# A step table for attention with half units: normalisation, projection, latents, maxima and V products at other places

## The chip, the cores and the metric

One core of one Trainium2 chip. The metric is the device time of one execution in microseconds (us). A measurement of the kernel before is the median of its runs; the profile is one further execution.

## The reference

Sixteen batches of 256 tokens with 128 channels pass four layers, each added to its input:

```python
x = x + attn_a(_layernorm(x))   # 16 heads of 8, causal over 256 tokens, Wqkv / Wproj
x = x + ffn(_layernorm(x))      # latent attention (RoPE, causal over 256) and 4 experts
x = x + attn_b(_layernorm(x))   # state-space mixer
x = x + ffn(_layernorm(x))
```

Attention, in the first layer and in both ffn layers, is softmax(q k^T / sqrt(8)) v for 16 heads. In `attn_a` q, k and v come from one product with Wqkv and are laid out anew by a reshape; in `ffn` (F layers) q is x Wq, and k and v are made from a latent of 64 channels that is normalised; q and k get RoPE. The matrix products of scores need float32 accuracy, so q and k are split into three bf16 parts each (hi, mid, lo).

## The kernel before

`program` runs the layers "AFSF". Attention is a software pipeline over batches, written as a table. One **slot** starts one batch (batch c) and works at the same time on batches c-1 to c-4. Each step of a batch has a time tau in **units**; twelve units are a slot. `attention_slot` (defined beside `batch_steps`) takes, for the batch d slots back, all steps with `tau // UNITS == d`, and sorts all of them by (`tau % UNITS`, place of the phase in `PHASES`). Every engine (PE, DVE, ACT, POOL, and SP for DMAs) walks this one list and issues its own part of each step, in order, so the table is the order of each engine's queue. Where a text says "at 4" this is `tau % 12`. Nothing is timed: an engine waits on semaphores, and the table decides only what stands before what. Inside the loops of `attention` a slot is unrolled three times.

The steps of a batch, with the lines that they issue:
- `stats` (L294, L298 on DVE): mean and variance; on POOL `rstd_chain`, two steps in the first attention, seven (L418 to L438) in F layers. `norm` (L306, in F layers also L310, DVE): normalises into XN. `T` (L573, PE): transposes XN into bank 6; ACT copies it to HT (L488 / L493).
- `proj`, first attention: eight products (L589); ACT (L500) and DVE (L318) evacuate two banks to QKVG, ACT writes it to DRAM (`act_a_out`, L761). `a_in` (L771, SP) reads it back, laid out anew, into RT. `order_v` (L463, POOL) copies v to VT; `kv` (L599, PE) transposes it.
- `proj`, F layers: latents (L606) and q (L611) on PE; statistics of the latents (L340, L344) and RoPE of q (L326, L331) on DVE; their root (L445, L448) on POOL. `latnorm` (L351, DVE), `latT` (L620 PE, L508 ACT), `kv` (L629, L633 PE): k with RoPE on DVE, and v. `v` (L522, ACT) copies v into VP.
- `hi0`/`hi1` (L532, ACT), `split0`/`split1` (L364, L367 DVE; L455 POOL): the bf16 parts of q (0) and k (1). With the split SP writes the parts to DRAM (L778); `pack00`, `pack10` and so on (first digit q or k, second the half of the heads) read them back into q_tile (L790) and k_tile (L795, three DMAs), each after the parts' writes have landed.
- `s`, units 0 to 11 (tau 18 to 29): scores with queries on partitions, mask product (L646 or L653) and products with the heads (L650 or L656), in two banks in turn; `dve_max` (L382, L385) takes the maxima, and a unit of scores waits for the maxima of the unit two before it. `j = u % 3`: units with j < 2 hold two heads, units with j = 2 four half heads.
- `max` (L472 to L481, POOL) splits the maxima, `max_T` (L688, PE) transposes them, ACT copies them (L538) and sends them to q_tile by DMA (L541); scores with keys on partitions need this row.
- `st`, units 0 to 11 (tau 35 to 46): scores with keys on partitions, again two banks; `act_exp` (L548) makes PR, a ring of six. `st` of unit u waits for the exponential of unit u-2.
- `pv` (L714, PE), every third unit: V products of four heads from three units of PR, which frees three places of the ring. Then `y_copy` (L555 ACT), `y_turn` (L725 PE), `y` (L392, L395 DVE), `y_T` (L732 PE, L566 ACT), `project` (L740, L742 PE; L403 DVE adds to x).

So one slot of PE's queue has 24 score units, four sets of V products (batches c-3 and c-4) and one each of the other steps. In the table before (columns are units), the first attention has `T` and `proj` at 2 and 3, `hi0`, `order_v` and `split0` at 11, `hi1` and `split1` at 0 and V products at 0, 3, 6, 9; the F layers `T` 4, `proj` 5, `latnorm` 7, `kv` 10. The st units of the next batch begin at 11, its s units at 6. Steps with the same number go in the order of `PHASES`: st, y_copy, max_T, prelude, s, max, y_turn, pv, y, y_T, project.

Of the kernel before, what the change touches and what calls it, by code (L numbers as in the profile page):

```python
# [26 lines left out]
NB, T, C = 16, 256, 128  # L27
# [131 lines left out]
def program(nc, x_in, w, out, layers="AFSF"):  # L159
    with ExitStack() as ctx:  # L160
# [619 lines left out]
        def sp_pack(sp, b, op, half):  # L780
# [11 lines left out]
            else:  # L792
                src = k_dram[b.m].rearrange("d i h t -> (d i) (h t)")[:, cols]
                for i in range(3):
# [1 line left out]
                                 src).then_inc(qk_packed[b.m][half], 16)  # L796

        PHASES = ("st", "y_copy", "max_T", "prelude", "s", "max", "y_turn", "pv", "y", "y_T", "project")
        PRELUDE = {"M": {"stats": 0, "norm": 3, "T": 4, "proj": 5, "hi0": 6, "split0": 7, "latnorm": 7,
                         "pack00": 8, "latT": 8, "kv": 10, "hi1": 11, "split1": 11, "pack10": 12, "pack01": 12, "pack11": 12,  # L800
                         "v": 14},
                   "A": {"stats": 0, "norm": 1, "T": 2, "proj": 3, "a_in": 9, "order_v": 11, "hi0": 11,
                         "split0": 11, "pack00": 12, "kv": 12, "hi1": 12, "split1": 12, "pack10": 13, "pack01": 13,
                         "pack11": 13, "v": 14}}
        S_AT, EX, PV_LAG = 18, 35, 2

        def batch_steps(kind):

            steps = [(tau, "prelude", step, 0) for step, tau in PRELUDE[kind].items()]
            steps += [(S_AT + u, "s", "s", u) for u in range(UNITS)]  # L810
            steps += [(EX + u, "st", "st", u) for u in range(UNITS)]
            steps += [(EX + PV_LAG + u, "pv", "pv", u) for u in range(UNITS)]
            last_s, last_pv = S_AT + UNITS - 1, EX + PV_LAG + UNITS - 1
            steps += [(last_s, "max", "max", 0), (last_s + 3, "max_T", "max_T", 0)]
            steps += [(last_pv + 1, "y_copy", "y_copy", 0), (last_pv + 2, "y_turn", "y_turn", 0),
                      (last_pv + 2, "y", "y", 0), (last_pv + 3, "y_T", "y_T", 0),
                      (last_pv + 5, "project", "project", 0)]
            return steps

        STEPS = {kind: batch_steps(kind) for kind in "AM"}  # L820

        def attention_slot(at):
# [898 lines left out]
```

## Time and profile before

| | us |
|---|---|
| median of 3 runs (lowest to highest) | 1995.29 (1988.42 to 2000.63) |
| the profiled execution, its own time | 1994.11 |
| span of its records | 1992.3 |
| PE busy / DVE / ACT / POOL, share of the span | 87% / 60% / 33% / 29% |
| mean granted clock of TensorE, share of full speed | 0.896 |
| first attention, to the first transposition of the F layer | 0 to 385 |
| first F layer: attention to its last projection, then experts | 385 to 736, to about 998 |
| mixer | to about 1350 |
| second F layer: attention, then experts | to 1723, to the end |

The span runs from the first to the last instruction; the time of the execution has 1.8 us more around it. PE is TensorE's matmuls, PEld its weight loads, DVE VectorE, ACT ScalarE, POOL GpSimd, SP the queue that issues DMAs (SPq, ACTq: the issues themselves). The granted clock is 1.00 at full speed and 0.50 at the lower level. In a timeline, [x <- y] is idle time before the instruction and what ended it.

### The profile page before, as it was taken

How to read it: one execution, taken by the hardware profiler on the slowest of the kernel's cores; microseconds unless marked ns; L12 is line 12 of the kernel's file. 1: busy time of each engine (PE TensorE's matmuls, PEld its weight loads, DVE VectorE, ACT ScalarE, POOL GpSimd, SP SyncE). 2: the span in 40 equal slices, each digit the busy share in tenths (PEclk: the TensorE clock that was granted, in tenths of full speed). 3: DMA queues.
4: the chain of work that ended last, by engine and by line, in shares of the span. 5: the costliest groups of instructions: out<-in, count | busy, mean ns of one | idle time of the engine just before them, and what ended most of it. 6: DMA issues, size and time to landing. Idle time of an engine off the chain costs nothing. (4 is left out here: it accounts for less than half of the span.)

```text
span 1992.3 us, 39305 instructions
## 1 busy us (share of the span) xinstructions
PE 1734.2 (87%) x12560; PEld 1176.3 (59%) x12560; DVE 1188.6 (60%) x2841; ACT 665.4 (33%) x1330; POOL 571.7 (29%) x1075
## 2 busy tenths in 40 slices
PE   2687888899999979999979888983899999799999
PEld 1455555566666646766745655662566666467766
DVE  3555555677777724344358888872677777344442
ACT  1244444445455542122112222220255455321121
POOL 3111111232322202222145555544232322122221
PEclk9688888999999989999967787675699999799999
DMA  5433343332322300000000000001233322000000
GB/s 166 117 99 99 108 111 105 99 88 79 88 80 83 87 8 1 1 0 0 0 0 1 0 0 0 0 0 32 77 86 81 85 80 79 1 6 11 5 11 11
DMA packets 105513, 98.93 MB, mean 50 GB/s; under 512 B 41241, under 2 KB 90137, under 8 KB 105148
## 3 DMA queue, kind: packets, MB, share of 16 engines
q1 hardware_dynamic: 75820, 90.08, 16.2%
q10 hardware_dynamic: 29584, 7.47, 1.8%
q8 instruction: 59, 0.97, 0.2%
q14 instruction: 50, 0.41, 0.1%
HBM read 69.06 MB, written 27.26 MB: 48 GB/s over the span
## 5 line engine op out<-in xcount | busy, mean ns | idle before, releaser
L548 ACT ACTIVATE PR<-bank 128x512 f32<-128x512 f32 x576 | 341.6, 596 | 373.9 <-PE bank L650 239.0
L382 DVE TENSOR_REDUCE NM<-bank 128x2 f32<-128x512 f32 x384 | 257.7, 684 | 56.5 <-PE bank L650 55.1
L646 PE MATMUL bank<-w_c_masks,w_c_identb 128*128 128x256 bf16 x768 | 219.0, 285 | 32.4 <-DMA q_tile<-NMT 22.6
L1066 PE MATMUL bank<-w_e_w,q_tile 128*128 128x128 f32 x2048 | 245.7, 278 | 0.0
L1066 PEld LDWEIGHTS bank<-w_e_w,q_tile 128*128 128x128 f32 x2048 | 233.5, 192 | 14.5 <-issue 14.5
L1041 PE MATMUL bank<-HT,w_e_w 128*128 128x512 f32 x512 | 233.2, 604 | 0.0
L1053 ACT ACTIVATE q_tile<-bank,w_e_b 128x512 f32<-128x512 f32 x128 | 87.9, 687 | 384.6 <-PE bank L1041 384.6
L1089 POOL TENSOR_TENSOR X<-X,YE 128x512 f32 (+1 forms) x64 | 81.0, 1266 | 372.7 <-DVE YE L1078 372.7
L1078 DVE TENSOR_TENSOR YE<-bank,OH 128x512 f32<-128x512 f32 x64 | 44.3, 692 | 221.4 <-PE bank L1066 221.4
L714 PE MATMUL bank<-PR,VP 128*32 128x256 f32 (+1 forms) x3072 | 169.8, 340 | 1.4 <-ACT PR L548 1.4
L653 PE MATMUL bank<-w_c_masks,w_c_identb 128*128 128x512 bf16 x384 | 154.1, 401 | 18.3 <-DVE NM L382 18.3
L1041 PEld LDWEIGHTS bank<-HT,w_e_w 128*128 128x128 f32 x512 | 95.4, 194 | 102.0 <-issue 102.0
L385 DVE TENSOR_REDUCE NM<-bank 128x4 f32<-128x512 f32 x192 | 132.5, 690 | 37.3 <-PE bank L656 30.6
L650 PE MATMUL bank<-k_tile,q_tile 72*128 72x256 bf16 x768 | 154.7, 284 | 0.0
L650 PE MATMUL bank<-q_tile,k_tile 75*128 75x256 bf16 x768 | 152.8, 281 | 0.0
L455 POOL TENSOR_TENSOR parts<-rest,parts 128x256 bf16<-128x256 f32 x96 | 64.2, 669 | 274.6 <-DVE parts L367 273.2
L1051 DVE TENSOR_SCALAR q_tile<-bank,w_e_b 128x512 f32<-128x512 f32 x128 | 94.8, 748 | 67.5 <-PE bank L1041 67.5
L714 PEld LDWEIGHTS bank<-PR,VP 128*32 128x32 f32 x3072 | 81.6, 111 | 78.7 <-issue 42.0
L646 PEld LDWEIGHTS bank<-w_c_masks,w_c_identb 128*128 128x128 bf16 x768 | 77.2, 100 | 60.2 <-DMA q_tile<-NMT 21.7
L573 PE MATMUL bank<-w_c_ident,XN 128*128 128x128 f32 x96 | 23.7, 333 | 100.4 <-DVE XN L306 83.5
L650 PEld LDWEIGHTS bank<-k_tile,q_tile 72*128 72x128 bf16 x768 | 78.6, 102 | 11.8 <-issue 1.5
L650 PEld LDWEIGHTS bank<-q_tile,k_tile 75*128 75x128 bf16 x768 | 78.1, 102 | 10.2
(185 smaller groups left out, 2892.9 us busy)
## 6 DMA issues: line engine op xcount, KB each, us to landing
q_tile<-q_dram SPq DMA_DIRECT2D x96, 288.0 KB
k_tile<-k_dram SPq DMA_DIRECT2D x288, 96.0 KB
q_dram<-parts SPq DMA_DIRECT2D x144, 64.0 KB, 2.0
k_dram<-parts SPq DMA_DIRECT2D x144, 64.0 KB, 2.0
a_dram<-QKVG ACTq DMA_DIRECT2D x16, 384.0 KB, 4.9
RT<-a_dram SPq DMA_DIRECT2D x48, 128.0 KB, 2.6
w_e_w<-e_w SPq DMA_DIRECT2D x2, 1024.0 KB, 5.9
out<-X SPq DMA_DIRECT2D x8, 256.0 KB, 2.3
```

The costliest lines, as they stand in the source:

```text
L382: dve.tensor_reduce(NM[:, b.m, h:h + 3:2, 1], src[:, :].rearrange("p (h k) -> p h k", h=2), AX.X, ALU.max, negate=True).then_inc(S["score_ ...
L385: dve.tensor_reduce(NM[:, b.m, head(q, 0):head(q, 0) + 7:2, 0], src[:, :].rearrange("p (h k) -> p h k", h=4), AX.X, ALU.max, negate=True). ...
L548: act.activation(PR[:, u % PR_RING, :], bank[ST_BANK[u % 2]][:, :], ACT.Exp, scale=SCALE).then_inc(S["exps_done"], 1)
L646: pe.matmul(dst[:, :].rearrange("p (h t) -> p h t", h=2)[:, :, full * P:(full + 1) * P], identb[:, :], mask[:, 0:2, :], start=True, stop=F ...
L650: mm = pe.matmul(dst[:, i * T:(i + 1) * T], lhs[:, h, full * P:(full + 1) * P], rhs[:, h, :], start=False, stop=(i == 1), skip_group_check ...
L653: pe.matmul(dst[:, :].rearrange("p (h t) -> p h t", h=4), identb[:, :], mask, start=True, stop=False, skip_group_check=True)
L714: mm = pe.matmul(bank[YACC_BANK][rows, end - cols:end], VP[b.m][:, place:place + V_WIDTH], PR[:, v % PR_RING, at:at + cols], start=(q == 0 ...
L1041: pe.matmul(bank[HID_BANK[c % 4]][:, :], W["e_w1"][:, c * P:(c + 1) * P], HT[:, b.m, :], start=True, stop=True).then_inc(S["hid_ready"], 1)
L1051: eng.tensor_scalar(dst, src, bias, 0.0, ALU.add, ALU.max).then_inc(S["hid_dve"], 1)
L1053: eng.activation(dst, src, ACT.Relu, bias=bias).then_inc(S["hid_act"], 1)
L1066: mm = pe.matmul(dst[:, t * P:(t + 1) * P], HID[e % 2][:, i, t * P:(t + 1) * P], W["e_w2"][:, c * P:(c + 1) * P], start=False, stop=(i == ...
L1089: pool.tensor_tensor(X[:, e_cols(b)], X[:, e_cols(b)], YE[:, e % 2, :], ALU.add).then_inc(S["ye_added"], 1)
```

## The change

Only numbers of the table change. Steps can now stand at half units. `pack01`, `hi1` and others change places too; the order of phases, all instructions, buffers and semaphores stay.

```diff
-        PRELUDE = {"M": {"stats": 0, "norm": 3, "T": 4, "proj": 5, "hi0": 6, "split0": 7, "latnorm": 7,
-                         "pack00": 8, "latT": 8, "kv": 10, "hi1": 11, "split1": 11, "pack10": 12, "pack01": 12, "pack11": 12,
-                         "v": 14},
-                   "A": {"stats": 0, "norm": 1, "T": 2, "proj": 3, "a_in": 9, "order_v": 11, "hi0": 11,
-                         "split0": 11, "pack00": 12, "kv": 12, "hi1": 12, "split1": 12, "pack10": 13, "pack01": 13,
-                         "pack11": 13, "v": 14}}
-        S_AT, EX, PV_LAG = 18, 35, 2
+        PRELUDE = {"M": {"stats": 0, "norm": 3.5, "T": 4.5, "proj": 5.5, "latnorm": 6, "hi0": 7.5, "split0": 7.5,
+                         "latT": 7.5, "pack00": 8.5, "kv": 9.5, "hi1": 10, "split1": 10.5, "pack10": 10.5,
+                         "pack11": 10.5, "pack01": 13, "v": 15},
+                   "A": {"stats": 0, "norm": 2, "T": 4, "proj": 4.5, "a_in": 8.5, "order_v": 10.5, "hi0": 10.5,
+                         "split0": 11, "hi1": 12.5, "pack00": 13.5, "kv": 13.5, "split1": 13.5, "pack01": 13.5,
+                         "pack10": 14.5, "pack11": 14.5, "v": 14.5}}
+        S_AT, EX, PV_LAG = 18, 35, 3
...
-            steps += [(last_s, "max", "max", 0), (last_s + 3, "max_T", "max_T", 0)]
-            steps += [(last_pv + 1, "y_copy", "y_copy", 0), (last_pv + 2, "y_turn", "y_turn", 0),
-                      (last_pv + 2, "y", "y", 0), (last_pv + 3, "y_T", "y_T", 0),
-                      (last_pv + 5, "project", "project", 0)]
+            steps += [(last_s, "max", "max", 0), (last_s + 2.0, "max_T", "max_T", 0)]
+            steps += [(last_pv + 0.5, "y_copy", "y_copy", 0), (last_pv + 2.0, "y_turn", "y_turn", 0),
+                      (last_pv + 2.0, "y", "y", 0), (last_pv + 3.0, "y_T", "y_T", 0),
+                      (last_pv + 4.0, "project", "project", 0)]
```

Key "A" is the first attention, "M" the F layers. `last_pv` itself grows by one with PV_LAG, so y_copy goes from 49 to 49.5, y_turn and y from 50 to 51, y_T from 51 to 52, and project stays at 53. V products stand at 1, 4, 7 and 10, each behind st and s of that unit. `max_T` goes from 8 to 7. In the new order of DVE's queue `stats` of the first attention stands before `split1` of the batch before; in ACT's queue `hi0` stands before the exponential of st(0).

## Rows read from the trace of the kernel before

**Rows 1.** windows: engines busy (instructions), clock, DMA; first attention, both F layers
```profile
105.00:384.60 279.60, 233.23 (x2162) 158.19 (x2162) 158.60 (x329) 125.95 (x268) 44.51 (x113) 0.90 0.40 105
384.60:676.70 292.10, 273.32 (x2753) 189.18 (x2753) 223.87 (x556) 147.71 (x316) 85.80 (x225) 1.00 0.31 84
1430.20:1664.00 233.80, 216.78 (x2197) 149.83 (x2194) 178.38 (x443) 118.76 (x253) 68.93 (x180) 1.00 0.30 83
```
**Rows 2.** PE's waits in the first F layer's attention: us in total, times, longest
```profile
PE bank L573 <- DVE XN L306: 8.6, 15, 0.7
PE bank L653 <- DVE NM L382: 8.2, 15, 0.6
```
**Rows 3.** PE's waits, second F layer's attention, 1430 to 1664 us
```profile
PE bank L573 <- DVE XN L306: 7.5, 12, 1.0
PE bank L653 <- DVE NM L382: 6.7, 12, 0.6
```
**Rows 4.** PE's waits in the first attention, 105 to 384.6 us
```profile
PE bank L573 <- DVE XN L306: 26.3, 12, 3.1
PE bank L646 <- DMA q_tile<-NMT: 14.9, 12, 2.2
PE bank L646 <- DMA k_tile<-k_dram: 5.5, 3, 2.1
```
**Rows 5.** timeline, two slots of the first attention: start, us, engine [idle]
```profile
281.36 0.40 POOL L463 COPY VT<-RT 128x256 f32<-128x256 f32 x1 [3.71 <-DMA RT<-a_dram]
284.00 0.41 ACT L532 ACTIVATE parts<-RT 128x256 bf16<-128x256 f32 x1
289.70 0.69 PE L573 MATMUL bank<-w_c_ident,XN 128*128 128x128 f32 x2 [2.99 <-DVE XN L306]
```
**Rows 6.** windows of the first attention behind two of PE's waits, with PE's clock
```profile
290.00:296.00 6.00, 6.00 (x23) 4.19 (x22) 1.73 (x4) 2.16 (x4) 0.00 (x0) 0.50 0.43 126
354.20:357.00 2.80, 2.80 (x21) 1.68 (x22) 1.95 (x5) 1.66 (x4) 0.67 (x2) 0.50 0.10 25
```
**Rows 7.** timeline of PE in an F slot: V products and three score units
```profile
525.16 0.86 PE L714 MATMUL bank<-PR,VP 128*32 128x256 f32 x16
525.95 0.39 PE L653 MATMUL bank<-w_c_masks,w_c_identb 128*128 128x512 bf16 x1
526.40 0.27 PE L646 MATMUL bank<-w_c_masks,w_c_identb 128*128 128x256 bf16 x1
526.74 0.27 PE L646 MATMUL bank<-w_c_masks,w_c_identb 128*128 128x256 bf16 x1
```
**Rows 8.** the page's groups of instructions: the maxima of two heads
```profile
L382 DVE TENSOR_REDUCE NM<-bank 128x2 f32<-128x512 f32 x384 | 257.7, 684 | 56.5 <-PE bank L650 55.1
```
**Rows 9.** timeline of POOL, F slot: first and last step of the root
```profile
536.24 0.22 POOL L418 TENSOR_SCALAR rs<-mv 128x2 f32<-128x2 f32 x1 [0.82 <-DVE mv L298]
539.60 0.19 POOL L438 TENSOR_TENSOR rs<-rs 128x2 f32<-128x2 f32 x1 [0.18 <-POOL rs L435]
```
**Rows 10.** timeline, first attention: split0 and split1 on DVE and POOL
```profile
354.99 0.43 DVE L364 TENSOR_TENSOR rest<-RT,parts 128x256 f32<-128x256 f32 x1 [2.36 <-ACT parts L532]
355.95 0.67 POOL L455 TENSOR_TENSOR parts<-rest,parts 128x256 bf16<-128x256 f32 x1 [1.74 <-DVE parts L367]
356.26 0.64 DVE L364 TENSOR_TENSOR rest<-RT,parts 128x256 f32<-128x256 f32 x1
```
**Rows 11.** timeline, first attention: projection, loaded, next projection, unit 0's scores
```profile
340.19 2.03 PE L589 MATMUL bank<-HT,w_a_w 128*96 128x256 f32 x8
353.44 0.28 PE L646 MATMUL bank<-w_c_masks,w_c_identb 128*128 128x256 bf16 x1 [1.54 <-DMA q_tile<-NMT]
353.81 0.40 POOL L463 COPY VT<-RT 128x256 f32<-128x256 f32 x1 [6.18 <-DMA RT<-a_dram]
361.55 1.89 PE L589 MATMUL bank<-HT,w_a_w 128*96 128x256 f32 x8
369.32 0.28 PE L646 MATMUL bank<-w_c_masks,w_c_identb 128*128 128x256 bf16 x1 [1.36 <-DMA k_tile<-k_dram]
```

## The prediction

> **What bounds the kernel now.** Read first the windows by stage [rows 1]. In the attention of the two F layers PE is busy for 273.3 of 292.1 us and 216.8 of 233.8 us at clock 1.00; in the first attention, from 105 to 384.6 us, for 233.2 of 279.6 us at a mean clock of 0.90. The change touches only attention; experts and mixer stay. These windows begin and end at starts of L573 (one per batch, always at one place of the slot): 12, 15 and 12 slots, so a slot of the first attention lasts 23.3 us and one of an F layer 19.5 us.
>
> Then read PE's waits. F layers: 8.6 us for XN and 8.2 us for a maximum (NM) over 15 slots [rows 2], 7.5 and 6.7 us over 12 [rows 3]: 1.1 to 1.2 us a slot, and a few tenths in waits of PE's weight loads beside them. First attention: 26.3 us for XN, 14.9 for the row of maxima (NMT's DMA), 5.5 for a pack [rows 4]: 3.9 us a slot. The wait for XN has a second price: after one of 2.99 us [rows 5] the granted clock is 0.50 for six whole us [rows 6], the lower of TensorE's two levels (1.2 of 2.4 GHz). A mean of 0.90 is half speed in a fifth of the time, so 0.10 x 23.3 = 2.3 us a slot are lost. 23.3 - 3.9 - 2.3 = 17.1 us is PE's own work in such a slot.
>
> For the F slot I add PE's work up from starts: a score unit with j<2 takes 526.74 - 526.40 = 0.33 us, one with j=2 526.40 - 525.95 = 0.44, a quarter's V products 0.79 and 0.1 of issue [rows 7]. 16 x 0.33 + 8 x 0.44 + 4 x 0.9 = 12.4 us; the projections, transposes and products of the other steps make up about 5.0. So 17.4 us of work in 19.5 us.
>
> **F slots, part by part.** No instruction is added or removed; steps change places in the queues.
> - Key/value step from 10 to 9.5. It then stands before score unit st(11) and the V products of that place (0.44 + 0.9), so k is made 1.3 us earlier. DVE's queue behind it is RoPE, split1, stats and maxima; the wait of 0.5 us a slot for NM [rows 2] is unit 8's for the maximum of unit 6, behind stats. Counting the queue on from k: RoPE 1.1, maximum of unit 4 0.7 (one takes 684 ns [rows 8]), split1 0.7, maximum 0.7, stats 0.9, maximum 0.7. That ends about 0.3 us before PE comes to unit 8, as pv(11) too now stands ahead of it. I take the wait as gone; next late is the same maximum.
> - Normalisation 3 to 3.5, transposition 4 to 4.5. PE now has a score unit (0.33), V products (0.9) and y's transposition (0.28) ahead of L573: 1.5 us of cover against a wait of 0.6. But XN comes no earlier: POOL's seven steps of the inverse root take 539.60 + 0.19 - 536.24 = 3.55 us [rows 9], and DVE has the maximum of unit 9 and y (1.5 us) before it. In my count XN is ready just as PE arrives. Gone, with nothing to spare.
> - Projection 5 to 5.5. DVE takes the maximum of unit 11 before latents and RoPE instead of after them, so POOL splits the maxima some 2 us earlier, and max_T can go from unit 8 to 7 without a wait. latnorm at 6 now stands before the maximum of unit 0 on DVE and waits for POOL behind the split: DVE idles 0.5 us, and that maximum comes 0.1 us before PE asks for it at unit 2. latT at 7.5 comes just right.
> - hi0, split0, packs, V's copy: their users (scores from 18, V products from 38) are far; nothing. The V products one unit later change only their place: the ring of six still frees a slot before the exponential that wants it is issued. Neither a cost nor a gain of their own.
>
> PE's 17.4 us then has margins of 0 to 0.3 us at four places. The bounds of an F slot are 17.4 (all waits gone) and 19.7 (each gap back elsewhere, and 0.2 more at latnorm). I take 18.2, nearer the lower end since each wait of [rows 2, 3] gets cover: 1.3 us x 27 slots = 35 us.
>
> Here a rule of the Trainium skill weighs in. While POOL's subtraction runs from 355.95, DVE's takes 0.64 us, against 0.43 us for its like at 354.99 [rows 10]. The Trainium skill (SBUF — State Buffer, Who interferes with whom) says that a DVE instruction with two SBUF inputs contends with a GpSimd one that reads SBUF; the trace agrees, with those 0.2 us. The change puts the RoPE's sum beside POOL's split; by the rule that is 0.2 us a slot on margins of none, 5 us in 27, and the time would be 1958 instead of what follows.
>
> **First attention, part by part.** Here a loop runs through DRAM: projection 340.19, VT copy (so loaded) 353.81 [rows 11], 13.6 us for the evacuations, the write and the read back; the six batches whose projection ran at full clock have 12.7 to 14.0, mean 13.5, which I take. Before, from loaded to next projection it took 7.8 us (to 361.55), by way of hi0, split0, hi1, split1, stats, root, XN, L573. In slow slots 2.6 us more were lost, since hi0 stood behind an exponential of st(0), which waited for NMT (loaded 281.36, hi0 284.00 [rows 5]).
> - max_T a unit earlier, with a V product (0.9) more between it and st(0): covers the wait for NMT (1.54 there [rows 11], 1.2 on average). A price: PE comes to max_T about 0.9 us before POOL's split is done, since DVE's two evacuations of the projection stand before the maximum of unit 11.
> - split1 leaves the way to XN (stats now goes first), norm is a unit later, T two: the wait for XN goes, 2.2 us a slot.
> - But the projection is 1.5 units later in the slot and its readers, hi0 and order_v, half a unit earlier, and hi0 now stands before the exponential of st(0). PE has 10.7 us of work from the projection to st(2), which needs that exponential (11.5 with the wait at max_T); it is done at 13.5 + 0.4 + 0.6 + 0.1 = 14.6. A new wait of 3.1 us at st(2), and 0.5 at the maximum of unit 5 behind split0. From st(2) to the next projection PE has 6.4 us.
> - The loop is then 13.5 + 1.1 + 6.4 + 0.5 = 21.5 us at full clock. The packs make a second loop, of two slots: loaded to unit 0 of the scores 369.32 - 353.81 = 15.5 us [rows 11] (pack01 goes ahead of pack10, in SP's wait for the parts); 13.5 + 15.5 + 13 of PE = 42, 21 a slot. A wait at unit 0 takes from the one at st(2), so neither need be 3 us.
> - Clock: 1.54 us of waiting was followed by 2.8 at 0.50, 2.99 by six [rows 6]. I take 2.7 us at half speed on the loop, 1.3 lost: 22.8 us a slot. Bounds: 21.0 (no clock lost, a trip of 13) to 25.3 (a trip of 14, six us at half speed). The value is near the middle since the rows show both kinds of wait: 12 slots x 0.5 = 6 us gained.
>
> Fill and drain, where few score units run, keep their chains: nothing.
>
> **Sum.** The profiled execution took 1994.1 us (span 1992.3, 1.8 around it), 1.2 below the median of the three, 1995.3. 1994.1 - 35 - 6 = 1953 us.
>
> **Rivals.**
> - A, both give more: the first attention's waits stay short and the clock up (21.3 us a slot, 24 gained), and F slots come to 17.8 (46). 1994 - 70 = 1924. For it: two loops share the waiting. Against: no margins in the F slot, and 1.54 us did cost clock.
> - B, the gaps come back: F slots stay at 19.1, as XN or LN is late at its new place (POOL's 3.55 us start no earlier than stats lets them). 27 x 0.4 + 6 = 17: 1977. For it: the chain to XN isn't shortened. Against: PE has 1.5 us more in front of it.
> - C, the other side: a step of the prelude blocks the queue in front of score work. In the first attention ACT stands at hi0, PE waits over 3 us at st(2) and runs six us at half speed: 25.3 us a slot, 24 lost; in the F layers DVE stands at latnorm and they stay at 19.7, 5 lost. 1994 + 29 = 2023. It decides once the F slots gain under 0.9 us each. For it: a trip of 14.0 was seen. Against: POOL has the time for both in the F slot.
> - D, nothing moves: a slot is held by chains as long as before, the table shifts only where PE waits: 1994.
>
> **How the numbers follow.** Forecast 0.46, A 0.21, B 0.15, C 0.07, D 0.11. 1% (20 us) is about what a measurement of this kernel can tell from no change. Forecast and A are faster by more, of B 0.09: 0.76. C is slower, 0.07; the rest of B and D, 0.17, within 1%. The range leaves out C, some of D and the far end of A: from 1914 (F slots at 17.6, first attention at 21.0) to 1988.
>
> **What would show it.** In the profile after: L573's starts 18.2 us apart in the F layers, 22 to 23.5 in the first attention; there no wait of PE for XN and none for NMT, in their place one for an exponential (PR) or for NM right after VT's copy, 1 to 3 us, and one of up to 3 us for a pack. F layers: waits for NM and XN below 4 us in all each. I am wrong if L573 still waits there by 0.5 us or more, if F slots exceed 19 us, or if the first attention's exceed 24.5 us.

## The result, and the profile after

The changed kernel takes 1899.05 us (median of 3 runs, 1899.04 to 1901.46): a ratio of 0.9536 to the kernel before, with a 95% interval of 0.9509 to 0.9562. 95 us are gone where 41 were forecast (1953, in a range from 1914 to 1988), so the forecast had the direction and less than half of the size. The profiled execution has a span of 1897.3 us.

The windows by stage after, in the form of [rows 1]: first attention, then the attention of both F layers, again cut at starts of L573 (12, 15 and 12 slots; columns are PE, PEld, DVE, ACT, POOL, then PE's clock, DMA share and GB/s).

```profile
100.80:350.20 249.40, 220.00 (x2148) 147.95 (x2145) 153.60 (x329) 126.07 (x265) 44.98 (x113) 0.93 0.44 117
350.20:618.80 268.60, 262.43 (x2754) 189.76 (x2753) 227.03 (x556) 147.12 (x315) 85.81 (x225) 0.99 0.32 92
1362.90:1573.90 211.00, 206.42 (x2192) 149.77 (x2192) 180.57 (x444) 117.51 (x250) 68.57 (x180) 1.00 0.33 92
```

A slot of the first attention fell from 23.3 to 20.8 us. (The last of the 12, in which the first F layer takes over, is not like the others: it went from 24.6 to 26.2 us, and the eleven before it from 23.2 to 20.3.) In the F layers the last ten slots of the first one fell from 19.46 to 17.55 us each and twelve of the second from 19.48 to 17.59. By the starts of L573 the 95 us are: 30.3 in these 12 slots of the first attention, 23.5 and 22.7 in the two F stretches, 4.2 in the first four slots of all, 7.3 in the first three of the second F layer, and 7.0 between and behind them, where the drains lie. The 4.2 and the 7.3 scatter between kernels with the same steps there (the experiments below): the first four slots took 77.7 us here, 80.1 and 80.9 us in two others, and the first three of the second F layer 53.5 us here and 53.3 to 57.9 in nine others. So of these two pieces some 3 and 4 us may be chance.

PE's waits after, first attention (100.8 to 350.2 us), against [rows 4]:

```profile
PE bank L646 <- DMA k_tile<-k_dram: 25.9, 12, 4.6
PE bank L653 <- ACT PR L548: 2.1, 4, 0.8
PE bank L646 <- DVE NM L385: 1.2, 4, 0.3
```

The waits for XN (26.3 us) and for NMT (14.9) are gone, and a single one has taken their place: unit 0 of the scores waits for its k pack, 2.2 us a slot. On the exponentials (PR) fall only 2.1 us in all, where the prediction had counted a new wait of 3.1 us a slot and expected to see 1 to 3.

PE's waits after in the first F layer's attention (384 to 600 us), against [rows 2]:

```profile
PE bank L620 <- DVE LN L351: 2.7, 10, 0.3
PE bank L573 <- DVE XN L306: 0.2, 1, 0.2
```

The wait for a maximum is gone, that for XN nearly, and LN shows a quarter of a microsecond a slot at the place that the prediction called "just right".

An F slot lost 1.9 us, but PE's logged waits in it had been only 1.1 to 1.2 us. The rest was time that the profile counts as busy: in the second F layer PE is busy for 216.8 / 12 = 18.1 us a slot before and 206.4 / 12 = 17.2 after, with the same instructions. The waits of PE's weight loads show where it went. Before, the last ten slots of the first F layer (482 to 677 us) have

```profile
PEld bank L653 <- DVE NM L382: 8.3, 10, 0.9
PEld bank L573 <- DVE XN L306: 6.0, 8, 0.8
```

and after, 1.0 us for XN is all that is left of these two. The prediction had put them down as "a few tenths" beside PE's own waits.

The timeline of the first attention after, one batch's way from loaded to the next loaded (against [rows 5, 11]):

```profile
196.12 0.42 ACT L532 ACTIVATE parts<-RT 128x256 bf16<-128x256 f32 x1
196.28 0.40 POOL L463 COPY VT<-RT 128x256 f32<-128x256 f32 x1 [7.32 <-DMA RT<-a_dram]
204.01 1.89 PE L589 MATMUL bank<-HT,w_a_w 128*96 128x256 f32 x8
207.29 0.38 ACTq L761 DMA_DIRECT2D a_dram<-QKVG  x1
209.99 0.28 PE L646 MATMUL bank<-w_c_masks,w_c_identb 128*128 128x256 bf16 x1 [1.84 <-DMA k_tile<-k_dram]
212.21 1.36 SPq L771 DMA_DIRECT2D RT<-a_dram  x2
216.23 0.41 ACT L532 ACTIVATE parts<-RT 128x256 bf16<-128x256 f32 x1
216.38 0.40 POOL L463 COPY VT<-RT 128x256 f32<-128x256 f32 x1 [6.99 <-DMA RT<-a_dram]
```

hi0 (L532) starts together with the copy to VT, on the data's arrival; before, it stood up to 4.3 us behind (2.6 in [rows 5]). The trip (from the start of the projection to the start of the copy to VT, so "loaded") is 12.4 us here. Behind the wait of 1.84 us the clock falls:

```profile
210.00:211.00 1.00, 1.00 (x11) 1.00 0.88 237
212.00:214.00 2.00, 2.00 (x20) 0.50 0.21 29
215.00:216.00 1.00, 1.00 (x15) 1.00 0.52 134
```

(Windows of PE alone, with clock, DMA share and GB/s.) So a wait of 1.84 us was followed by some three us at 0.50, about as the 2.8 of [rows 6]. A wait of this length does not always do it. In the same trace a longer one left the clock at full speed:

```profile
311.94 0.28 PE L646 MATMUL bank<-w_c_masks,w_c_identb 128*128 128x256 bf16 x1 [2.35 <-DMA k_tile<-k_dram]
312.00:318.00 6.00, 6.00 (x76) 1.00 0.37 99
```

### The profile page after: what moved, and what is told of

Same layout as the page of the kernel before. It is cut to its first block and busy times, and to the rows that moved or that the text cites. A ratio compares the mean times of both kernels' runs of the same rounds, so it can differ in the third digit from the quotient of the medians.

```text
span 1897.3 us, 39306 instructions
## 1 busy us (share of the span) xinstructions
PE 1690.0 (89%) x12560; PEld 1161.0 (61%) x12560; DVE 1187.4 (63%) x2841; ACT 665.1 (35%) x1330; POOL 575.0 (30%) x1075
## 5 line engine op out<-in xcount | busy, mean ns | idle before, releaser
L548 ACT ACTIVATE PR<-bank 128x512 f32<-128x512 f32 x576 | 337.4, 595 | 278.8 <-PE bank L650 135.5
L382 DVE TENSOR_REDUCE NM<-bank 128x2 f32<-128x512 f32 x384 | 256.3, 684 | 60.0 <-PE bank L650 57.9
L646 PE MATMUL bank<-w_c_masks,w_c_identb 128*128 128x256 bf16 x768 | 217.7, 284 | 43.8 <-DMA k_tile<-k_dram 39.1
L385 DVE TENSOR_REDUCE NM<-bank 128x4 f32<-128x512 f32 x192 | 132.1, 688 | 66.3 <-PE bank L656 66.1
L653 PE MATMUL bank<-w_c_masks,w_c_identb 128*128 128x512 bf16 x384 | 151.3, 394 | 6.0 <-ACT PR L548 4.5
L646 PEld LDWEIGHTS bank<-w_c_masks,w_c_identb 128*128 128x128 bf16 x768 | 76.3, 99 | 81.4 <-issue 41.0
L650 PEld LDWEIGHTS bank<-k_tile,q_tile 72*128 72x128 bf16 x768 | 78.4, 102 | 9.9 <-issue 0.6
L656 PEld LDWEIGHTS bank<-k_tile,q_tile 72*128 72x128 bf16 x768 | 62.2, 101 | 28.3 <-issue 4.4
```

Of the source, the lines that this page charges most:

```text
L382: dve.tensor_reduce(NM[:, b.m, h:h + 3:2, 1], src[:, :].rearrange("p (h k) -> p h k", h=2), AX.X, ALU.max, negate=True).then_inc(S["score_ ...
L385: dve.tensor_reduce(NM[:, b.m, head(q, 0):head(q, 0) + 7:2, 0], src[:, :].rearrange("p (h k) -> p h k", h=4), AX.X, ALU.max, negate=True). ...
L548: act.activation(PR[:, u % PR_RING, :], bank[ST_BANK[u % 2]][:, :], ACT.Exp, scale=SCALE).then_inc(S["exps_done"], 1)
L646: pe.matmul(dst[:, :].rearrange("p (h t) -> p h t", h=2)[:, :, full * P:(full + 1) * P], identb[:, :], mask[:, 0:2, :], start=True, stop=F ...
L650: mm = pe.matmul(dst[:, i * T:(i + 1) * T], lhs[:, h, full * P:(full + 1) * P], rhs[:, h, :], start=False, stop=(i == 1), skip_group_check ...
L653: pe.matmul(dst[:, :].rearrange("p (h t) -> p h t", h=4), identb[:, :], mask, start=True, stop=False, skip_group_check=True)
```

## The experiments

Each has its own time and its ratio to the kernel before, run beside it on the same chip. "A slot" is the mean of the same 12 slots of the first attention, "F slot" that of the last ten of the first F layer, from starts of L573. Before: 23.31 and 19.46; after: 20.79 and 17.55 us. Two cautions. The kernel before took 1989.3 to 1995.3 us (medians) beside the different runs, so a time set against the changed kernel's 1899 is good to about 5 us; where it is close, take the ratios. And the A slot of one and the same table moves from trace to trace: 23.31, 23.74 and 23.85 us for the first attention of the kernel before (before, f_only, turn2_f_before), 20.63, 20.79 and 20.91 for that of the changed one (kv10, after, turn2_f_after). So a difference of 0.3 us between A slots says nothing. The F slot moves by 0.02 or less.

### Which part gives what

**First attention's prelude alone** (only the "A" row of PRELUDE as after).

> Only the first attention's prelude is changed; F layers' prelude, V products, y and maxima stay at the old places. Theory (the first attention is set by the loop through DRAM and the k pack, not by the tail): PE's wait for XN goes, the one for NMT stays near 1.2 us; its slots go from 23.3 to 21 to 22 us, and F slots stay at 19.5: 15 to 30 us less than before, about 1972. Rival (the parts only work together, since V products one unit later give the cover): first attention within 0.5 us of 23.3 a slot, about 1990.

1969.3 us, 0.9872 (0.9846 to 0.9898): 25 us less. A slot 21.72, F slot 19.47. The wait for XN is gone, that for NMT stays, with 17.6 us over ten waits. This is as the theory had it.

**F layers' prelude alone** (only the "M" row).

> Only the F layers' prelude is changed. Theory (an F slot is PE's own 17.4 us of work plus what is not covered; the maxima and XN need the key/value step earlier and the transposition later): F slots 18 to 18.5 us, the wait for a maximum at unit 8 gone, part of the one for XN left; 28 to 40 us less than before, about 1960. Rival (the tail carries the F gain): F slots 19 or more, under 15 us less.

1945.5 us, 0.9745 (0.9709 to 0.9781): 49 us less, more than the 28 to 40 expected. F slot 17.96: without any change to the V products, the waits for XN and for a maximum are gone (0.3 us for XN in 14 slots). The bulk of the F gain is this row of the table.

**Tail alone** (PV_LAG 3, the steps of y, max_T two units behind the maxima).

```diff
-        S_AT, EX, PV_LAG = 18, 35, 2
+        S_AT, EX, PV_LAG = 18, 35, 3
-            steps += [(last_s, "max", "max", 0), (last_s + 3, "max_T", "max_T", 0)]
+            steps += [(last_s, "max", "max", 0), (last_s + 2.0, "max_T", "max_T", 0)]
...
```

> Only V products, y and max_T move; both preludes stay. Theory: alone this is worth little: the wait for NMT goes in the first attention (up to 1.2 us a slot, 15 us), while in F layers max_T at 7 stands too early for POOL's split (0.5 to 0.8 us of new wait a slot, 27 slots): 1985 to 2005. Rival: V products later are what frees PE: 30 us or more less.

2088.1 us, 1.0474 (1.0442 to 1.0506): 93 us **slower**, which neither theory had. A slot 22.11, better, F slot 23.55, four us worse. PE's waits in its F slots (400 to 660 us, 11 slots) and the window of the same stretch:

```profile
PE bank L573 <- DVE XN L306: 17.4, 11, 1.7
PE bank L688 <- POOL NMP L481: 14.0, 12, 1.6
PE bank L646 <- DVE NM L385: 9.6, 11, 0.9
PE bank L732 <- DVE YO L395: 2.9, 10, 0.3
400.00:660.00 260.00, 216.08 (x2080) 154.46 (x2080) 170.01 (x417) 110.99 (x239) 64.41 (x169) 0.94 0.25 69
```

In a slot that is 1.6 us for XN (in the table the V products no longer stand in front of L573), 1.3 for the split of the maxima (DVE still does latents and RoPE before the maximum of unit 11, so max_T at 7 is too early) and 0.9 for a maximum; and the mean clock is down to 0.94, which is 1.4 us a slot. I had priced the second at 0.5 to 0.8 and the others, and the clock, at nothing.

**Everything but the tail.**

> Both preludes changed, tail as before: V products, y and max_T at their old places. Theory: most of the 95 us stays: first attention gets back the wait for NMT (+12 us in 12 slots), F slots lose 0.2 to 0.4 us (+5 to 10): 1915 to 1922. If the parts add up, its gain is that of the two preludes alone together (first_only and f_only). Rival: the tail is half of the gain: 1945.

1925.05 us, 0.965 (0.9625 to 0.9676). A slot 21.48, F slot 17.99. The two preludes add up: 25 + 49 = 74 against 70. The tail, +93 us by itself, is worth -26 us on top of them. The wait for NMT is back with 19.0 us over 12, and that is the tail's part in the first attention (0.7 us a slot). Its other part is 0.4 us in each F slot, where PE's logged waits are the same 0.3 us a slot with and without it, and PE's busy time is what falls (17.66 to 17.25 us a slot). Which of the tail's moves gives this (V products, y or max_T) was not separated.

### The F slot after: is it PE's own work?

**y_turn twice in the F layers, after and before** (the same result written twice; from its start to the next step's it takes 0.87 us instead of 0.44 by the timeline, so the price is 0.44 us).

```diff
-            for t in range(NT):
+            for t in [t for _ in range(2 if kind in "M" else 1) for t in range(NT)]:
                 for g in range(2):
                     mm = pe.transpose(bank[Y_BANK]...
...
```

> The changed kernel with the four transpositions of y_turn done twice in the F layers (same result), 0.45 us more of PE work in each of 32 batches. Theory (after the change PE's own work sets an F slot): the full price shows, F slots 17.55 + 0.45 = 18.0 us, 12 to 15 us in all. Rival (another engine's queue or a chain sets the slot): under 5 us.

> The kernel before with the same doubling of y_turn in the F layers. Theory (its F slots have 1.2 us of waits behind chains through DVE and POOL: the doubled step stands in front of the wait for XN and takes from it): under half of the price shows, F slots up by 0 to 0.2 us, 0 to 7 us in all. Rival (PE's work set the slot before as well): 12 to 15 us.

After: 1911.75 us, 0.9597 (0.9552 to 0.9642) against 0.9536, F slot 17.79 (+0.24), 17.84 in the second F layer (+0.25). Before: 1994.85 us, 1.0021 (0.9996 to 1.0047), F slot 19.46 (+0.00): there the work goes into the wait for XN. PE's waits in the doubled kernel before, 400 to 600 us (6.2 us for XN in the same window without the doubling):

```profile
PE bank L653 <- DVE NM L382: 5.5, 10, 0.6
PE bank L573 <- DVE XN L306: 2.2, 6, 0.5
```

So before, chains set the F slot: PE can be given 0.44 us and nothing shows. After, a little over half of it shows (0.25 of 0.44 us). Of the rest 0.1 us is the weight load's wait for XN (1.0 us over ten slots without the doubling, none with it); where the last tenth went is not known. The time, 12.7 us more, lies in the range of my expectation (12 to 15), but its mechanism, the full price in each slot, does not hold: 32 slots x 0.25 make 8 us, and the other 5 lie within the uncertainty of two times from different sessions. PE's own work sets most of the slot, not all of it.

**Key/value step late** (F layers, kv 9.5 to 10.25).

> The changed kernel with the key/value step of the F layers at 10.25, behind st(11), s(4) and the V products of unit 8 instead of ahead of them (1.7 us of PE work later). Theory (the earlier key/value step is what took the wait for a maximum at unit 8 away): a wait of PE for NM of 0.5 to 1.5 us a slot is back, F slots 18.0 to 19.0, 12 to 40 us more. Rival (that wait went because of the V products' new place): within 5 us.

1931.4 us, 0.9723 (0.9679 to 0.9767), 32 us more; F slot 18.67. The size is as expected, the reading isn't clean. The wait for NM is 0.3 us a slot and not 0.5 to 1.5, it is L646's for a maximum of L385, not L653's for one of L382 as in [rows 2], and exponentials are late too. ACT's timeline (idle before, and what ended it):

```profile
513.82 0.60 ACT L548 ACTIVATE PR<-bank 128x512 f32<-128x512 f32 x1 [0.23 <-PE bank L656]
517.34 0.42 ACT L532 ACTIVATE parts<-RT 128x256 bf16<-128x256 f32 x1 [2.92 <-DVE RT L331]
517.66 1.06 ACT L548 ACTIVATE PR<-bank 128x512 f32<-128x512 f32 x2
```

hi1, left at 10, now stands ahead of the step that feeds it and holds ACT for 2.9 us, with exponentials behind it. That k's place matters is shown; that it does so by the maximum of unit 6 alone is not.

### The first attention: what sets 20.8 us

**hi0 behind the exponential of st(0), after; hi0 ahead of it, before.**

```diff
 hi0_behind (on the changed kernel)
-                   "A": {... "order_v": 10.5, "hi0": 10.5,
+                   "A": {... "order_v": 10.5, "hi0": 11,
 hi0_first_before (on the kernel before)
-                   "A": {... "a_in": 9, "order_v": 11, "hi0": 11,
+                   "A": {... "a_in": 9, "order_v": 10.5, "hi0": 10.5,
```

> The changed kernel with hi0 of the first attention at 11, behind the exponential of st(0) on ACT instead of ahead of it. Prediction's step under test: that hi0 ahead of that exponential holds ACT and makes PE wait. If it does, the first attention gains 0.3 to 0.6 us a slot (4 to 8 us). Theory after reading the trace (ACT reaches hi0 when its data has just landed, since PE has already lost the time at the k pack): within 3 us of the changed kernel.

> The kernel before with order_v and hi0 of the first attention at 10.5 instead of 11, so that hi0 goes ahead of the exponential of st(0); nothing else. The prediction priced this place as a new wait of PE. Theory from hi0_behind (hi0 waits up to 4 us behind that exponential, on the loop to the next projection): hi0 starts right when RT has landed, slots of the first attention get 1 to 2 us shorter, 12 to 24 us in all. Rival (the prediction's): the same or longer.

Behind: 1916.5 us, 0.9613 (0.958 to 0.9646), 17 us more; A slot 22.70. Neither expectation came out: by the prediction's step this place was to gain, by my theory it was to change nothing. Ahead, on the kernel before: 1974.9 us, 0.992 (0.9893 to 0.9946), 15 us less; A slot 22.35. Both agree: hi0 ahead of that exponential is worth 1 to 1.9 us a slot with the packs where they are (below, packs_soon takes the gain away). ACT's and POOL's timeline of hi0_behind:

```profile
207.75 0.40 POOL L463 COPY VT<-RT 128x256 f32<-128x256 f32 x1 [8.23 <-DMA RT<-a_dram]
208.23 0.60 ACT L548 ACTIVATE PR<-bank 128x512 f32<-128x512 f32 x1 [0.49 <-PE bank L656]
209.86 0.60 ACT L548 ACTIVATE PR<-bank 128x512 f32<-128x512 f32 x1 [1.03 <-PE bank L650]
210.36 0.41 ACT L532 ACTIVATE parts<-RT 128x256 bf16<-128x256 f32 x1
```

Loaded at 207.75, and hi0 starts at 210.36 because ACT waits for a score unit of st(0) that PE has not come to. Here the score work blocks the prelude, and not the other way round.

**Two thirds of the k packs' bytes left out** in the first attention.

```diff
+                small = b.layer == 0 and (not isinstance(b.n, int) or b.n >= 3)
+                at = half * H * T // 2
                 for i in range(3):
+                    if small and i:
+                        sp.dma_start(k_tiles[b.m][i * 3 * HD:(i + 1) * 3 * HD, at:at + T],
+                                     src[:, 0:T]).then_inc(qk_packed[b.m][half], 16)
+                    else:
...                  (the copy as it was)
```

> The changed kernel, but in the first attention, from its fourth batch on, two of the three copies of a k pack bring only one head's columns instead of eight heads' (so k is incomplete there). All issues and waits stay, a third of the bytes of a k pack are left. PE waits 28.8 us for k packs in 13 slots of the changed kernel. Theory 1 (the loop through the packs alone sets the slot of the first attention, 20.8 us): the packs land 1 us or more sooner, the wait goes to under 1 us and slots fall to 19.5 us or less. Theory 2 (the loop through DRAM and hi0 ties with it): the wait for k packs shrinks, one for an exponential (PR) or NM at the start of the slot takes its place, and slots stay above 20.3 us.

1880.0 us, 0.9443 (0.9406 to 0.9479); A slot 18.93. PE's waits from 105 to 345 us, and the window (the changed kernel has clock 0.93 there):

```profile
PE bank L646 <- DMA k_tile<-k_dram: 11.8, 12, 1.9
PE bank L653 <- ACT PR L548: 3.1, 8, 0.6
PE bank L646 <- DVE NM L385: 3.0, 11, 0.3
PE bank L646 <- DMA q_tile<-NMT: 1.9, 3, 0.8
105.00:345.00 240.00, 219.56 (x2252) 149.56 (x2254) 162.45 (x354) 131.73 (x279) 47.96 (x121) 1.00 0.41 107
```

The wait for k fell by more than half, to 1.0 us on average, the mean clock rose to 1.00, and the trip through DRAM, in which no byte was changed, fell from 12.6 to 11.4 us. The whole difference is in one piece: the write of QKVG to DRAM lands 3.8 us after its issue instead of 5.0. So bytes in flight lengthen both loops. The clock's part of the gain is 0.07 x 20.8 = 1.5 of 1.9 us at most. Theory 1 has the slot right, but not that it is the packs' loop alone.

**The packs sooner, split1 early, pack01 late.**

```diff
 packs_soon: "hi0": 11, "split1": 13, "pack10": 13.5, "pack01": 14.5
 packs_hi0:  "split1": 13, "pack10": 13.5, "pack01": 14.5   (hi0 stays at 10.5)
 split1_early: "hi1": 12, "split1": 12
 q01_late: "pack01": 20.75
```

> The changed kernel with hi1 and split1 of the first attention back at 12, where DVE does split1 of the batch before ahead of stats. Theory (that place made XN late, but XN has two units more now, and k's parts come 2 us sooner): no wait for XN at the new place of T, packs land sooner, slots of the first attention get shorter by 0.3 to 1 us (4 to 14 us in all). Rival (split1 ahead of stats is what cost 2.2 us a slot): the wait for XN is back, 0.5 us or more a slot, and the time rises by 6 us or more.

> The changed kernel with three moves in the first attention: split1 at 13 (ahead of the maximum of unit 7 on DVE, and k's parts ahead of pack00 on SP), pack10 ahead of pack01, hi0 at 11. Theory (the pack loop sets the slot): k packs land about 1 us sooner, which over a loop of two slots is 0.5 us a slot and some clock: 6 to 15 us less than the changed kernel's 1899. Rival (DRAM loop): within 3 us.

> The changed kernel with split1 of the first attention at 13 and pack10 ahead of pack01, as in packs_soon, but hi0 left at 10.5. packs_soon and the changed kernel took the same time, while hi0 at 11 alone cost 17 us. Theory (both loops of the first attention count: hi0 on the one, packs on the other): this version gains what hi0 at 11 hid in packs_soon, 8 to 17 us: 1882 to 1891. Rival (what the packs gain is lost to more waiting at the start of the slot): 1896 to 1902.

> The changed kernel with pack01 of the first attention behind a_in of the next batch on SP (at 20.75), so 288 KB less stand in the queue ahead of pack10. Theory (bytes in flight lengthen both loops, as kpack_small shows with two thirds of the k packs' bytes gone): pack10 lands 0.5 to 1 us sooner, 3 to 12 us less. Rival (pack01 then lands too late for s(6), and stands against the load of RT): PE waits for q_tile at the start of the slot, 5 us or more longer.

1897.7, 1900.2, 1901.7 and 1907.4 us (0.9515, 0.9543, 0.9564 and 0.9592; intervals of about 0.0035 to 0.0045 to either side); A slots 20.76, 20.70, 20.83 and 20.82. None gains beyond its interval. For packs_soon, packs_hi0 and q01_late the rival's time came out (in the last PE waits 19.3 us for q_tile's pack, as the rival said, though its loss of 8 us is not clear of the noise and its A slot shows none). In split1_early the two first steps of the theory held and the gain did not: no wait for XN, a wait for k packs of 15.4 us instead of 25.9, and in their place 5.9 us for NM and 4.5 for exponentials. The waits do move. In packs_hi0, 105 to 345 us:

```profile
PE bank L653 <- ACT PR L548: 21.0, 12, 3.4
PE bank L646 <- DMA k_tile<-k_dram: 4.9, 7, 1.3
PE bank L646 <- DVE NM L385: 2.6, 9, 0.3
```

The packs are nearly on time, and now the wait that the prediction had priced appears: for an exponential at the start of the slot, 1.75 us on average. ACT's and PE's timeline of packs_hi0 shows it made as the prediction said, ACT standing at hi0 until the data has landed:

```profile
219.44 0.42 ACT L532 ACTIVATE parts<-RT 128x256 bf16<-128x256 f32 x1 [2.38 <-DMA RT<-a_dram]
219.76 1.06 ACT L548 ACTIVATE PR<-bank 128x512 f32<-128x512 f32 x2
220.40 0.39 PE L653 MATMUL bank<-w_c_masks,w_c_identb 128*128 128x512 bf16 x1 [1.31 <-ACT PR L548]
```

With hi0 behind that exponential and the same packs (packs_soon) the wait is for a maximum instead (L646 for NM of L385, 20.0 us over 12), and the time is the same. So the two loops do tie, and hi0's place is worth 17 us only while the packs are late.

**Projection earlier in the slot.**

```diff
 proj_back:      "norm": 1,   "T": 2, "proj": 3
 proj_mid:       "norm": 1.5, "T": 3, "proj": 3.5
 proj_mid_packs: "norm": 1.5, "T": 3, "proj": 3.5, "split1": 13, "pack10": 13.5, "pack01": 14.5
```

> The changed kernel with norm, T and proj of the first attention back at 1, 2 and 3. Theory A (the wait for XN went because split1 left DVE's queue ahead of stats; a projection earlier in the slot shortens the loop): slots up to 1 us shorter, -12 to 0 us. Theory B (XN is made no sooner than PE needs it at 4): PE waits for XN again, 1 us or more a slot, and the time rises by 10 us or more.

> The changed kernel with the first attention's norm, T and proj at 1.5, 3 and 3.5, split1 at 13 and pack10 ahead of pack01. packs_hi0 freed the pack loop and PE then waited 21 us for exponentials, on the loop through DRAM; proj_back shortened loaded-to-projection from 7.7 to 5.8 us and then waited for packs. Theory (two loops tie, so only both moves together show): slots of the first attention 20.2 us or less and 8 us or more off the changed kernel's 1899. Rival (a trip that starts earlier meets the packs' bytes and is as much longer, as in proj_back, where it rose from 12.5 to 13.7): within 4 us of 1899.

> The same places of norm, T and proj, with the changed kernel's packs. Theory (loops tie): the pack loop still holds, 1896 to 1902. If it were 1890 or less, the projection's place alone would have been the limit.

1899.1 us (0.9562, 0.9512 to 0.9613), 1894.8 (0.9516, 0.9489 to 0.9542) and 1896.5 (0.9533, 0.9506 to 0.956). All are the changed kernel's time within their intervals, so the later place of norm, T and projection gives nothing that can be measured in the first attention once split1 is out of the way. proj_back lies between its theories: no time lost, so not B, but no slot shorter (20.80) and 8.0 us of waiting for XN in 11 slots, so not quite A. proj_mid came out as its theory said. proj_mid_packs gained no more than 4.2 us, and its A slot (20.75) is far from the 20.2 of its theory: as good as the rival. The reason is in the two halves of the loop, means over batches 4 to 14 from the timelines, us (the sum is one slot without the changeover, so it is below the A slot):

| kernel | projection to loaded | of it, the write's issue to its landing | loaded to next projection | sum of the two halves |
|---|---|---|---|---|
| before | 13.6 | 4.8 | 9.5 | 23.1 |
| after | 12.6 | 5.0 | 7.7 | 20.3 |
| hi0_behind | 13.0 | 5.2 | 9.3 | 22.3 |
| proj_back | 13.5 | 5.6 | 7.0 | 20.5 |
| proj_mid_packs | 13.6 | 5.9 | 6.8 | 20.4 |
| q01_late | 11.2 | 3.7 | 9.5 | 20.7 |
| kpack_small | 11.4 | 3.8 | 7.4 | 18.8 |

What the second half gains by an earlier projection, the first gives back, and it does so in the write's landing (5.6 and 5.9 us instead of 5.0), while the packs are in flight. Of the variants of the changed kernel only the one with fewer bytes (kpack_small) shortens the sum. No complete version clearly beats the changed kernel.

## Why the prediction was right or wrong

- **Direction and place: right.** F slots and the first attention both got shorter, and experts and mixer stayed. The time is outside the range all the same, 15 us below its lower end, and 25 below rival A, the nearest case.
- **Where the 54 us between forecast and result lie:** 24 in the first attention's 12 slots (22.8 us each forecast, 20.8 measured), 11 in the 27 F slots (35 forecast, 46 measured), 18.5 in fill and drain (nothing forecast).
- **F slot, PE's own work of 17.4 us: right.** The slot is 17.55 now, 17.25 of it busy. **The choice of 18.2 was mis-sized.** I held back 0.8 us because four margins were counted as 0 to 0.3 us; in the steady slots three of them held with no wait of PE beyond 0.2 us, and LN costs a quarter of a microsecond. The sum had a warning: 17.4 us of work, 1.2 of waits and a few tenths do not make 19.5, and the missing time was in the weight loads' waits for NM and XN. I should have taken the count at its word, or the far end as likely.
- **Key/value step earlier takes the wait for a maximum: right in effect** (f_only has it gone without the V products' move; kv10 brings 1.1 us a slot back), the mechanism not isolated.
- **V products "neither a cost nor a gain of their own": wrong.** The whole tail, of which they are a part, costs 93 us alone and gives 26 us with both preludes. The prediction used them as cover for L573 and unit 8 and still called them free. A step whose sign depends on the others has a price.
- **The first attention's 22.8 us a slot: the step that failed** is "hi0 ahead of the exponential, a new wait of 3.1 us at st(2)", with the clock's loss on the same way. In the change PE waits for exponentials 2.1 us in all 12 slots, 0.2 a slot. The place is a gain, worth 17 us (hi0_behind) and 15 on the kernel before. The prediction's own rows had this gain (hi0 2.6 us late [rows 5]) and it counted it, but set a wait against it that was worked out with PE at full clock and with no wait at unit 0. PE comes later, since it has already lost 2.2 us at the k pack and in eight of the twelve slots runs at 0.50 behind that. The prediction even said that a wait at unit 0 takes from the one at st(2), and its sum kept the whole way through st(2) all the same. The mechanism is real (packs_hi0 shows it, 21.0 us, once the packs are early); it did not bind here.
- **The terms of that sum.** Trip 13.5 us: 12.6 measured. In the kernel before the projection ran wholly or partly at the lower clock in 7 of these 11 batches, after in none, and its results go out 3.2 us behind its start instead of 3.9; but the 13.5 were already of batches at full clock, and why these too became shorter is open. Loaded to next projection 1.1 + 6.4 + 0.5 = 8.0 us: 7.7 measured. Clock, 1.3 us on the loop: none measured there. The mean clock of 0.93 costs PE some 1.5 us a slot, but behind the k pack, beside the trip and not on it. So the loop is 20.3 us instead of 22.8, and 20.8 with the changeover slot. Together: 6 us forecast, 30 measured.
- **Loops tie near 21 us: right** in kind (packs_hi0 shows the other wait), at 20.3 instead of 21 to 21.5.
- **Max_T earlier covers NMT: right**, 15 us of waits went. **XN gone: right.** Either of its two reasons does most of it alone: the units given take all of the wait (split1_early has none, with split1 ahead of stats), split1's place takes two thirds (proj_back, with T at 2, has 0.7 us a slot left of 2.2).
- **"Fill and drain: nothing": wrong,** 18.5 us, a term put at nothing without a count. Of these 4.2 and 7.3 are in the first slots, some of it chance, as said above. In the second F layer's first three slots f_only already has 3.6 of the 7.3 us (57.2 against 60.8) and first_only 0.2; which step of the F prelude does it was not tried.
- **Contention of DVE and POOL, 5 us: not there.** In the ten last slots of the first F layer the RoPE's sum (L331) takes 0.42 to 0.43 us every time, before and after, beside a POOL instruction or not; after, the one beside it is the latents' root (L448) and not the split. In the first attention the change even took the contention of [rows 10] away: split1's subtraction takes 0.64 us before, in seven of the eight between 217 and 379 us, each beside POOL's subtraction, and 0.41 to 0.42 after, where it stands beside a step of the root (L421) instead.
- **Rival C** (a prelude step blocking score work) did not happen in the change, though two variants of it show it: in packs_hi0 hi0 holds ACT for the load, in kv10 hi1 holds it for 2.9 us.

## What to carry to other kernels

When a wait is removed from an in-order queue, add up the work of the engine behind it, and where every removed wait has a counted cover, forecast that sum; here small positive margins held. Look at the weight loads' waits as well as PE's: here they stood for 0.9 us a slot that the profile counts as busy. A step that waits for a trip through DRAM can pay in front of the steady work, once its data is about to land (15 to 17 us here), but only while no other loop is as long: with the packs sooner the same move gave nothing. Before a new wait goes into a sum, ask whether another wait ahead of it on the same engine has already paid for it. And price the parts of a table together: moves that cost 93 us alone gave 26 with the others.

## What the runs showed of the hardware

- One unchanged round through DRAM (384 KB written, the same read back) took 11.2 to 13.6 us from its projection on, as means of the kernels of the table. In the five of them that are the changed kernel with other places of steps or smaller packs, the write's issue follows the projection by the same 3.2 to 3.3 us, the read back takes 4.2 to 4.5 from its issue to the copy, and the write lands 3.7 us (q01_late) to 5.9 us (proj_mid_packs) after its issue, by what else of the core's DMAs is in flight.
- A wait of 1.84 us on PE was followed by some three us at a granted clock of 0.50, but one of 2.35 us in the same trace left it at 1.00, and so did one of 1.88 us in kpack_small (1.00 from 168 to 174 us). The length of a single wait did not decide it in these traces.
- A DVE subtraction that overlapped POOL's for 0.36 us took 0.64 us instead of 0.43; one that overlapped POOL's instruction of two columns (L421) for 0.25 us took 0.41 to 0.42.
